# Twenty 512-column bf16 products put into the first slots of the second biased cross-attention

## The chip, the cores and the metric

The program runs on one core of one Trainium2 chip. The metric is the time of one execution in microseconds (us) of device time; lower is better. Engines are named as the profile names them: PE (TensorE, matrix products), PEld (its weight loads), DVE (VectorE), ACT (ScalarE), POOL (GpSimd), SP (SyncE, which only issues the transfers). PSUM has eight banks, numbered here as the kernel numbers them.

## The reference, cut to what matters

Four layers follow each other on an input x of 8 batches x 256 rows x 128 columns, each an attention to a 96-column context and a feed-forward part, added to x with a gate:

```python
x = x + tanh(g_ffn[1])   * _L1_ffn_ref(layernorm(x), ...)          # latent attention, then 4 experts
x = x + tanh(g_xattn[2]) * _L2_xattn_ref(layernorm(x), ctx, ...)   # 16 heads of 8 columns

# inside _L2_xattn_ref, for each of 8 batches and 16 heads
q  = (x @ Wq.T + bq).reshape(b, l, h, dh)
kv = (y @ Wkv.T + bkv).reshape(b, m, h, 2 * dh)
k, v = kv[..., :dh], kv[..., dh:]
att = softmax(einsum('blhd,bmhd->blmh', q, k) / sqrt(dh), axis=2)
out = einsum('blmh,bmhd->blhd', att, v)
```

The place of the change is where the experts of the second layer end (`m1` in the kernel) and the attention of the third layer (`x2`) begins.

## The kernel before, in words

Every layer is a set of programs, one for each engine, written as Python generators. Each engine runs its instructions strictly in the order in which they were issued; engines meet only at semaphores. The function `in_turn` weaves `m1`, `x2` and the layers behind them by advancing their generators in a fixed pattern: the last batch of the experts is laid beside the first slots of `x2` (`alongside(m1, x2, 6)`), and then `x2` runs on its own for a while.

`x2` and the very first layer `x0` share one body, `cross_attention_programs`. Only `x2` gets `wo`, so `wo is not None` means `x2`. Its work is cut into slots. `slots(3)` counts from three batches before the first: slot index (b + 3) x 16 + n stands for batch b and head n. The pipeline is skewed. In each slot PE runs `pe_score_pair`:

- two products of 32 rows x 128 columns x 256 columns (line 513, `banks<-x_kT,x_qT`) which give the scores of one head in the form from which DVE takes the row maxima (line 527, `x_minus_max`). They use banks 0 and 1 in turn, and from the third head on a pair waits until DVE has read the bank two heads earlier. This work starts at slot 26.
- two products of the same size (line 519, `banks<-x_qT,x_kT`) which give the transposed scores for the exponential on ACT (line 535). They use banks 2 and 3 (`ST0` = 2) and are issued only from slot 48 on, when batch 0 is reached and its maxima have been placed beside the queries.

Between the pairs stand, by the slot's n: the key and value product (line 747, n = 0), the turn of the normalised rows (757, n = 1), the query product (762, n = 4), the turn of the keys (266, n = 6), of the queries (266, n = 8) and of the queries with their maxima (266, n = 13). The turns wait for POOL, which splits the values into bf16 parts. From slot 55 on every fourth slot has the mixing products (552), 16 passes in f32. So slots 26 to 47 have pairs for the maxima alone, and banks 2 and 3 lie idle in them; the experts wrote them last, and their readers are done before these slots.

The experts' last products on PE are those of line 2194 (`banks<-w_f_w,m_hiddenT`), the addition of their last result is DVE's L2118 and L2137.

Of the kernel before, what the change touches and what calls it, by code (L numbers as in the profile page):

```python
# [31 lines left out]
SMAX0, ST0, OUT0, MISC = 0, 2, 4, 6  # L32
# [218 lines left out]
H, DH, E = 16, 8, 32  # L251
# [91 lines left out]
def alive(b):  # L343
    return 0 <= b < B


def slots(lead):

    for i in range(-lead * H, (B + 1) * H + 1):
        yield i // H, i % H  # L350


def scored(b, n):

    return (b + 1, n + LAG) if n + LAG < H else (b + 2, n + LAG - H)


def mixed_at(b, n):

    i = b * H + n - MIX_SLOT  # L360
    if i % HG == 0 and alive(i // H):
        return i // H, (i % H) // HG
    return None
# [93 lines left out]
def pe_turn_k(K, pe, s, h, b):  # L457
    pe.wait_ge(s["v"].sem, s["v"].after(b))
    pe.wait_ge(s["ke"].sem, s["ke"].after(b))
    pe_turn_heads(K, pe, h["ke"], b % 2, h["misc"]).then_inc(s["kT_ps"].sem, 1)  # L460


def pe_turn_q(K, pe, s, h, b):
    pe.wait_ge(s["qe"].sem, s["qe"].after(b))
    pe_turn_heads(K, pe, h["qe"], b % 2, MISC + 1).then_inc(s["qT_ps"].sem, 1)
# [21 lines left out]
    K.nc.vector.tensor_copy(h["qT"][:, b % 3].rearrange("p g n -> p (g n)"), K.PS[:, h["misc"] + 1, :].bitcast(BF16)).then_inc(s["qmT"].sem, 1)  # L487


def head_strip(n):  # L490
    return n // HG, slice(E * (n % HG), E * (n % HG + 1))


def pe_score_pair(K, pe, s, h, b, n):


    nc = K.nc
    c, m = scored(b, n)
    if alive(c):
        if m == 0:  # L500
            pe.wait_ge(s["kT"].sem, s["kT"].after(c))
            pe.wait_ge(s["qT"].sem, s["qT"].after(c))
        if (c, m) >= (0, 2):
            pe.wait_ge(s["smax"].sem, s["smax"].after(c, m - 1))
    if alive(b):
        if n == 0:
            pe.wait_ge(s["qmT"].sem, s["qmT"].after(b))
        if (b, n) >= (0, 2):
            pe.wait_ge(s["p"].sem, s["p"].after(b, n - 1))
    for t in range(T):  # L510
        if alive(c):
            g, r = head_strip(m)
            mm = nc.tensor.matmul(K.PS[:, SMAX0 + m % 2, t * S:(t + 1) * S], h["qT"][r, c % 3, g, t * P:(t + 1) * P], h["kT"][r, c % 3, g, :],  # L513
                                  start=True, stop=True)
            if t == T - 1:
                mm.then_inc(s["smax_ps"].sem, 1)
        if alive(b):
            g, r = head_strip(n)
            mm = nc.tensor.matmul(K.PS[:, ST0 + n % 2, t * S:(t + 1) * S], h["kT"][r, b % 3, g, t * P:(t + 1) * P], h["qT"][r, b % 3, g, :],  # L519
                                  start=True, stop=True)  # L520
            if t == T - 1:
                mm.then_inc(s["st_ps"].sem, 1)
# [15 lines left out]
def pe_mix_group(K, pe, s, h, b, g):  # L538


    nc = K.nc
    pe.wait_ge(s["p"].sem, s["p"].after(b, HG * (g + 1)))
    if b >= 1 and g == 0:
        pe.wait_ge(s["o"].sem, s["o"].after(b - 1, 1))
    if b >= 1 and g == 2:
        pe.wait_ge(s["o"].sem, s["o"].after(b - 1))
    if g == 0:
        pe.wait_ge(s["v"].sem, s["v"].after(b))
    for kt in range(T):
        for j in range(HG):  # L550
            n = g * HG + j
            mm = nc.tensor.matmul(K.PS[E * j:E * (j + 1), OUT0 + g // 2, (g % 2) * S:(g % 2 + 1) * S], h["ve"][:, b % 3, kt * H + n, :],  # L552
                                  h["p"][:, n % (2 * HG), kt * S:(kt + 1) * S], start=kt == 0, stop=kt == T - 1)
    mm.then_inc(s["mixed"].sem, 1)
# [16 lines left out]
def dve_normalise_half(K, dve, steps, s, h, b, half, gate):  # L571


    nc, hs = K.nc, slice(half * H // 2, (half + 1) * H // 2)
    dve.wait_ge(s["ob"].sem, s["ob"].after(b, half + 1))
    ob = K.PS[:, OUT0 + half, :].rearrange("p (i e) -> p i e", e=E)
    nc.vector.reciprocal(h["rec"][:, half], ob[:, :, DH]).then_inc(steps.sem, 1)
    dve.wait_ge(steps.sem, steps.next())
    o = h["o"][:, b % 2].rearrange("p (t h e) -> p t h e", t=T, e=DH)[:, :, hs]
    rec = h["rec"][:, half].unsqueeze(2).broadcast_to([P, H, DH])  # L580
    if gate is None:
        nc.vector.tensor_tensor(o, ob[:, :, 0:DH], rec, ALU.mult).then_inc(s["o"].sem, 1)
    else:
        nc.vector.scalar_tensor_tensor(o, ob[:, :, 0:DH], gate, rec, ALU.mult, ALU.mult).then_inc(s["o"].sem, 1)


def pe_keep_busy(K, h, b, bank):
# [5 lines left out]
def cross_attention_programs(K, ctx, name, layer, wq, wkv, loaded, mask=None, bias=None, wo=None, load_all=None, rows_done=None):  # L593
# [133 lines left out]
    def tensor(pe):  # L727
        inputs, more = loaded(name), loaded("more") if load_all is not None else None
        if rows_done is not None:
            yield  # L730
        pe.wait_ge(inputs[1], inputs[0])
        pe.wait_ge(scaled.sem, scaled.after(0))
        for b, n in slots(3):
            c = b + 2
            pe_score_pair(K, pe, s, h, b, n)
            group = mixed_at(b, n)
            if group:
                pe_mix_group(K, pe, s, h, *group)
            if n == 0 and alive(c):
                if c >= 1:  # L740
                    pe.wait_ge(s["kT"].sem, s["kT"].after(c - 1))
                if more is not None and c == 1:
                    pe.wait_ge(more[1], more[0])
                if c >= 4 and wo is not None:
                    pe.wait_ge(s["rows_out"].sem, s["rows_out"].after(c - 4))
                for t in range(T):
                    mm = nc.tensor.matmul(K.PS[:, MISC, t * 2 * D:(t + 1) * 2 * D], K.ctxT[0:keys, c * S + t * P:c * S + (t + 1) * P], wkv[:],
                                          start=True, stop=True)
                mm.then_inc(s["kv_ps"].sem, 1)
            if n == 1 and alive(c):  # L750
                if c >= 2:
                    pe.wait_ge(s["qmT"].sem, s["qmT"].after(c - 2))
                elif c == 1:
                    pe.wait_ge(s["qT"].sem, s["qT"].after(0))
                pe.wait_ge(s["xn"].sem, s["xn"].after(c))
                for t in range(T):
                    mm = nc.tensor.transpose(K.PS[:, MISC + 1, t * P:(t + 1) * P], K.norm["xn"][:, c % 2, t], K.ident[:])
                mm.then_inc(s["xnT_ps"].sem, 1)
            if n == 4 and alive(c):
                pe.wait_ge(s["xnT"].sem, s["xnT"].after(c))  # L760
                for t in range(T):
                    mm = nc.tensor.matmul(K.PS[:, MISC + 1, S + t * D:S + (t + 1) * D], K.norm["xnT"][:, c % 2, t * P:(t + 1) * P], wq[:],
                                          start=True, stop=True)
                mm.then_inc(s["q_ps"].sem, 1)
            if n == 6 and alive(c):
                pe_turn_k(K, pe, s, h, c)
            if n == 5 and alive(b - 1):
                pe_turn_out_half(K, pe, s, h, b - 1, 1)
            if n == 8 and alive(c):
                pe_turn_q(K, pe, s, h, c)  # L770
            if n == 9 and alive(b - 1) and wo is not None:
                pe.wait_ge(s["kT"].sem, s["kT"].after(min(c, B - 1)))
                pe.wait_ge(s["o"].sem, s["o"].after(b - 1))
                for t in range(T):
                    mm = nc.tensor.transpose(K.PS[:, MISC, t * P:(t + 1) * P], h["o"][:, (b - 1) % 2, t * P:(t + 1) * P], K.ident[:])
                mm.then_inc(s["woT_ps"].sem, 1)
            if n == 12 and alive(b - 1) and wo is not None:
                pe.wait_ge(s["woT"].sem, s["woT"].after(b - 1))
                for t in range(T):
                    mm = nc.tensor.matmul(K.PS[:, MISC, S + t * D:S + (t + 1) * D], h["oT"][:, 2, t * P:(t + 1) * P], wo[:],  # L780
                                          start=True, stop=True)
                mm.then_inc(s["wo_ps"].sem, 1)
            if n == 13 and alive(b + 1):
                pe_turn_q_and_max(K, pe, s, h, b + 1)
            if n == 14 and alive(b):
                pe_turn_out_half(K, pe, s, h, b, 0)
            if wo is None and alive(b):
                last = min(c, B - 1)
                if n in (9, 12):
                    pe.wait_ge(s["kT"].sem, s["kT"].after(last))  # L790
                    pe_keep_busy(K, h, b, MISC)
            yield

    return Programs(s, gpsimd, vector, scalar, tensor)


# [2655 lines left out]
```

## Time and profile before

| | us |
|---|---|
| median of 3 runs | 1411.42 |
| lowest, highest | 1410.58, 1417.65 |
| the profiled execution's own time | 1409.41 |
| its span, first to last instruction | 1407.6 |
| busy in the span: PE, PEld | 1233.6 (88%), 859.7 (61%) |
| busy: DVE, ACT, POOL | 823.7 (59%), 639.9 (45%), 575.4 (41%) |
| chain that ended last: PE, DVE, POOL, issue, ACT | 37%, 6%, 4%, 3%, 2% |
| mean granted TensorE clock | 0.925 of full speed |

The profiled execution spends 1.8 us outside its span and lies 2.0 us below the median of the runs. All rows below are from it, in us from the start of its span. PEclk is the share of full speed that TensorE was granted; it has two levels, 1.00 (2.4 GHz) and 0.50 (1.2 GHz), so a mean between them is a stretch with both. A PE record holds the streaming of its columns and some 0.17 us of latency behind it, so the durations of single products overlap; what a product takes on PE is better read from the start of one row to the start of the next.

### The profile page before, as it was taken

How to read it: one execution, taken by the hardware profiler on the slowest of the kernel's cores; microseconds unless marked ns; L12 is line 12 of the kernel's file. 1: busy time of each engine (PE TensorE's matmuls, PEld its weight loads, DVE VectorE, ACT ScalarE, POOL GpSimd, SP SyncE). 2: the span in 40 equal slices, each digit the busy share in tenths (PEclk: the TensorE clock that was granted, in tenths of full speed). 3: DMA queues.
4: the chain of work that ended last, by engine and by line, in shares of the span. 5: the costliest groups of instructions: out<-in, count | busy, mean ns of one | idle time of the engine just before them, and what ended most of it. 6: DMA issues, size and time to landing. Idle time of an engine off the chain costs nothing.

```text
span 1407.6 us, 26172 instructions
## 1 busy us (share of the span) xinstructions
PE 1233.6 (88%) x9536; PEld 859.7 (61%) x9547; DVE 823.7 (59%) x2600; ACT 639.9 (45%) x1310; POOL 575.4 (41%) x1098
## 2 busy tenths in 40 slices
PE   6898555799999979998999889989989899989897
PEld 3444222367778735554888644436877476878786
DVE  5788486465544268882566678844555443465654
ACT  1677453355454436664222257764223554332332
POOL 4343373766753486620443444432233782000000
PEclk9999865699999969998999869978999999999999
DMA  5000000000000040000000000003000000000001
GB/s 132 12 1 2 1 1 0 0 1 1 1 1 1 1 134 2 3 2 1 2 0 0 1 1 2 2 2 133 1 1 1 1 1 1 1 1 0 0 0 31
DMA packets 15335, 16.84 MB, mean 12 GB/s; under 512 B 6403, under 2 KB 12564, under 8 KB 14582
## 3 DMA queue, kind: packets, MB, share of 16 engines
q1 hardware_dynamic: 15222, 15.34, 3.6%
q8 instruction: 70, 1.15, 0.3%
q14 instruction: 43, 0.35, 0.1%
HBM read 14.28 MB, written 1.05 MB: 11 GB/s over the span
## 4 chain that ended last, share of the span: by engine, by line
PE 37%; DVE 6%; POOL 4%; issue 3%; ACT 2%; DVEq 0%; POOLq 0%; ACTq 0%
PE banks L3064 6%; PE banks L2446 4%; PE banks L3072 4%; PE banks L2194 3%; PE banks L2472 2%; PE banks L2810 2%; PE banks L2184 2%; PE banks L513 1%; PE banks L552 1%; PE banks L2781 1%; PE banks L2795 1%; PE banks L2857 1%; DVE x_resident L2137 1%; DVE f_hiddenT L3005 1%; DVE x_minus_max L527 1%
## 5 line engine op out<-in xcount | busy, mean ns | idle before, releaser
L527 DVE TENSOR_REDUCE x_minus_max<-banks 128x2 f32<-128x512 f32 x256 | 169.7, 686 | 54.0 <-PE banks L513 52.7
L535 ACT ACTIVATE x_probs<-banks 128x512 f32<-128x512 f32 x256 | 151.7, 601 | 88.9 <-PE banks L519 87.6
L513 PE MATMUL banks<-x_kT,x_qT 32*128 32x256 bf16 x512 | 103.7, 304 | 21.7 <-DVE x_minus_max L527 10.7
L3064 PE MATMUL banks<-xnT,w_f_w 128*128 128x256 f32 x512 | 119.8, 379 | 0.0
L519 PE MATMUL banks<-x_qT,x_kT 32*128 32x256 bf16 x512 | 99.1, 290 | 3.1 <-ACT x_probs L535 2.4
L3064 PEld LDWEIGHTS banks<-xnT,w_f_w 128*128 128x128 f32 x512 | 93.0, 190 | 10.3
L3039 ACT ACTIVATE f_gate<-banks 128x512 f32<-128x512 f32 x64 | 38.2, 597 | 127.6 <-PE banks L3064 127.6
L1797 DVE CUSTOM_DVE_ANT_0 x_work<-banks,hide_later_keys 128x128 f32<-128x128 f32 (+1 forms) x256 | 79.7, 352 | 24.3 <-PE banks L1910 22.8
L3005 DVE TENSOR_TENSOR f_hiddenT<-banks,f_gate 128x512 f32<-128x512 f32 x64 | 44.0, 688 | 70.9 <-ACT f_gate L3039 70.4
L3072 PE MATMUL banks<-w_f_w,f_hiddenT 128*128 128x128 f32 x512 | 69.6, 279 | 15.1 <-DVE f_hiddenT L3005 15.1
L513 PEld LDWEIGHTS banks<-x_kT,x_qT 32*128 32x128 bf16 x512 | 28.5, 95 | 86.7 <-DVE x_minus_max L527 52.4
L1841 ACT ACTIVATE x_work<-banks 128x384 f32<-128x384 f32 x128 | 62.4, 494 | 40.2 <-PE banks L1916 39.3
L3072 PEld LDWEIGHTS banks<-w_f_w,f_hiddenT 128*128 128x128 f32 x512 | 64.9, 191 | 21.3 <-DVE f_hiddenT L3005 19.4
L1216 DVE TENSOR_REDUCE x_minus_max<-banks 128x2 f32<-128x512 f32 x64 | 43.2, 685 | 58.0 <-PE banks L1473 58.0
L552 PE MATMUL banks<-x_probs,x_v_with_ones 128*32 128x256 f32 x1024 | 72.8, 405 | 0.6 <-ACT x_probs L535 0.6
L222 POOL TENSOR_TENSOR ln_var_eps<-ln_mean_var,eps_1e 128x2 f32<-128x2 f32 x8 | 1.6, 195 | 173.4 <-DVE ln_mean_var L202 173.4
L2155 ACT ACTIVATE m_hiddenT<-banks,w_f_b 128x256 f32<-128x256 f32 x64 | 26.8, 470 | 87.8 <-PE banks L2184 87.8
L2194 PE MATMUL banks<-w_f_w,m_hiddenT 128*128 128x128 f32 x512 | 62.4, 277 | 3.9 <-DVE m_hiddenT L2125 3.9
L1503 PEld LDWEIGHTS banks<-x_v_with_one,x_probs 128*128 128x128 f32 x512 | 60.4, 192 | 5.6 <-issue 5.6
L2194 PEld LDWEIGHTS banks<-w_f_w,m_hiddenT 128*128 128x128 f32 x512 | 59.4, 192 | 6.7 <-ACT m_hiddenT L2155 6.6
L2184 PE MATMUL banks<-m_rowsT,w_f_w 128*128 128x256 f32 x256 | 61.6, 390 | 0.0
L1503 PE MATMUL banks<-x_v_with_one,x_probs 128*128 128x65 f32 x512 | 61.1, 272 | 0.0
(511 smaller groups left out, 3068.9 us busy)
## 6 DMA issues: line engine op xcount, KB each, us to landing
w_f_w<-in_f_w SPq DMA_DIRECT2D x5, 1024.0 KB, 7.0
out<-x_resident SPq DMA_DIRECT2D x1, 1024.0 KB, 5.1
x_resident<-in_x SPq DMA_DIRECT2D x1, 896.0 KB, 5.9
context_rows<-in_ctx SPq DMA_DIRECT2D x1, 768.0 KB, 4.9
contextT<-in_ctxT SPq DMA_DIRECT2D x1, 672.0 KB, 8.2
w_f_wg<-in_f_wg SPq DMA_DIRECT2D x1, 544.0 KB, 4.9
w_f_wu<-in_f_wu SPq DMA_DIRECT2D x1, 544.0 KB, 5.8
w_f_wd<-in_f_wd SPq DMA_DIRECT2D x1, 512.0 KB, 6.3
```

The lines of the kernel that those rows point to most:

```text
L513: mm = nc.tensor.matmul(K.PS[:, SMAX0 + m % 2, t * S:(t + 1) * S], h["qT"][r, c % 3, g, t * P:(t + 1) * P], h["kT"][r, c % 3, g, :], start ...
L519: mm = nc.tensor.matmul(K.PS[:, ST0 + n % 2, t * S:(t + 1) * S], h["kT"][r, b % 3, g, t * P:(t + 1) * P], h["qT"][r, b % 3, g, :], start=T ...
L527: K.nc.vector.tensor_reduce(h["nm"][:, b % 2, :, n], K.PS[:, SMAX0 + n % 2, :].rearrange("p (t n) -> p t n", t=T), AX_X, ALU.max, negate=T ...
L535: K.nc.scalar.activation(h["p"][:, n % (2 * HG)], K.PS[:, ST0 + n % 2, :], ACT.Exp).then_inc(s["p"].sem, 1)
L552: mm = nc.tensor.matmul(K.PS[E * j:E * (j + 1), OUT0 + g // 2, (g % 2) * S:(g % 2 + 1) * S], h["ve"][:, b % 3, kt * H + n, :], h["p"][:, n ...
L1503: mm = nc.tensor.matmul(K.PS[:, OUT0 + t, at:at + V1], p[:, (2 * c + j) % 4, kt * S + t * P:kt * S + (t + 1) * P], ve[:, b % 2, kt, 2 * c ...
L1797: ins = nc.vector.tensor_tensor_reduce(unused[:, m % 2, t, 0:w], K.PS[:, TOP + m % 2, t * P:t * P + w], hide[:, t, 0:w], -1.0, -HIDE, ALU. ...
L1841: nc.scalar.activation(h["p"][:, (b * H + n) % PROBS], K.PS[:, ST0 + n % 2, 0:WIDE], ACT.Exp).then_inc(s["p"].sem, 1)
L2184: mm = nc.tensor.matmul(K.PS[:, 2 * (e % 2) + c // 2, (c % 2) * S:(c % 2 + 1) * S], W["f1_w1"][:, (e * CE1 + c) * P:(e * CE1 + c + 1) * P] ...
L2194: mm = nc.tensor.matmul(K.PS[:, OUT0 + e % 2, t * D:(t + 1) * D], hT[:, e % 2, c, t * P:(t + 1) * P], W["f1_w2"][:, (e * CE1 + c) * D:(e * ...
L3064: mm = nc.tensor.matmul(K.PS[:, 2 * (e % 2) + k, c * S:(c + 1) * S], W[name][:, e * HE3 + c * P:e * HE3 + (c + 1) * P], K.norm["xnT"][:, u ...
L3072: mm = nc.tensor.matmul(K.PS[:, OUT0 + e % 2, t * D:(t + 1) * D], hT[:, e % 2, c, t * P:(t + 1) * P], W["f3_w2"][:, (e * CE3 + c) * D:(e * ...
```

## The change

`pe_hold_clock` issues a product of a full 128 x 128 identity in bf16 with 512 columns of a resident bf16 tile into one bank. It waits for nothing and signals nothing, and its result is never read. In `x2`, one such product into bank 2 is issued ahead of `pe_score_pair` in each of slots 28 to 47, so ahead of the pair's wait for the maxima. Nothing else is changed.

```diff
+def pe_hold_clock(K, bank, products):
+
+    for _ in range(products):
+        K.nc.tensor.matmul(K.PS[:, bank, :], K.identb[:], K.pick_pairs[:].rearrange("p c n -> p (c n)"), start=True, stop=True)
...
+HELD2 = 28, 48
...
         for b, n in slots(3):
             c = b + 2
+            if wo is not None and HELD2[0] <= (b + 3) * H + n < HELD2[1]:
+                pe_hold_clock(K, ST0, 1)
             pe_score_pair(K, pe, s, h, b, n)
```

First place, engine PE: the end of the experts and the first pairs, before. L2194 is an expert's second product, L266 the turns, L513 the pairs (two products a slot).

```order
L2194 MATMUL banks<-w_f_w,m_hiddenT 128x128 x8
L266 MATMUL banks<-identity_bf,x_q_expanded 128x128 x8
L513 MATMUL banks<-x_kT,x_qT 128x256 x14
L747 MATMUL banks<-w_x_wkv,contextT 128x256 x2
L513 MATMUL banks<-x_kT,x_qT 128x256 x2
L757 MATMUL banks<-identity,xn 128x128 x2
L513 MATMUL banks<-x_kT,x_qT 128x256 x6
```

The same place now; the pairs' line is 519, the key and value product's 758, the added product's 493.

```order
L2205 MATMUL banks<-w_f_w,m_hiddenT 128x128 x8
L266 MATMUL banks<-identity_bf,x_q_expanded 128x128 x8
L519 MATMUL banks<-x_kT,x_qT 128x256 x4
L493 MATMUL banks<-pick_pairs,identity_bf 128x512
L519 MATMUL banks<-x_kT,x_qT 128x256 x2
L493 MATMUL banks<-pick_pairs,identity_bf 128x512
L519 MATMUL banks<-x_kT,x_qT 128x256 x2
L493 MATMUL banks<-pick_pairs,identity_bf 128x512
L519 MATMUL banks<-x_kT,x_qT 128x256 x2
L493 MATMUL banks<-pick_pairs,identity_bf 128x512
L519 MATMUL banks<-x_kT,x_qT 128x256 x2
```

The first two pairs (slots 26 and 27) still stand together; from the third on each pair has a full-array product ahead of it.

Second place, engine PE: the last of these slots and the first with transposed scores (L519), before.

```order
L513 MATMUL banks<-x_kT,x_qT 128x256 x4
L266 MATMUL banks<-identity_bf,x_q_expanded 128x128 x8
L513 MATMUL banks<-x_kT,x_qT 128x256 x10
L266 MATMUL banks<-identity_bf,x_q_expanded 128x128 x8
L513 MATMUL banks<-x_kT,x_qT 128x256 x5
L519 MATMUL banks<-x_qT,x_kT 128x256
```

The same place now (L525 are the transposed scores); the last added product is that of slot 47.

```order
L519 MATMUL banks<-x_kT,x_qT 128x256 x2
L493 MATMUL banks<-pick_pairs,identity_bf 128x512
L519 MATMUL banks<-x_kT,x_qT 128x256 x2
L493 MATMUL banks<-pick_pairs,identity_bf 128x512
L519 MATMUL banks<-x_kT,x_qT 128x256 x2
L493 MATMUL banks<-pick_pairs,identity_bf 128x512
L519 MATMUL banks<-x_kT,x_qT 128x256 x2
L493 MATMUL banks<-pick_pairs,identity_bf 128x512
L519 MATMUL banks<-x_kT,x_qT 128x256 x2
L266 MATMUL banks<-identity_bf,x_q_expanded 128x128 x8
L493 MATMUL banks<-pick_pairs,identity_bf 128x512
L519 MATMUL banks<-x_kT,x_qT 128x256 x2
L493 MATMUL banks<-pick_pairs,identity_bf 128x512
L519 MATMUL banks<-x_kT,x_qT 128x256 x3
L525 MATMUL banks<-x_qT,x_kT 128x256
```

No instruction of another engine is added or moved.

## Rows read from the trace of the kernel before

**Rows 1.** The page, part 2, 40 equal slices: TensorE clock in tenths.

```profile
PEclk9999865699999969998999869978999999999999
```

**Rows 2.** Windows: span, then PE, PEld, DVE, ACT, POOL busy, PEclk, DMA share, GB/s.

```profile
797.00:800.00 3.00, 1.17 (x8) 0.36 (x8) 2.44 (x4) 0.00 (x0) 1.72 (x3) 1.00 0.00 0
800.00:803.00 3.00, 2.65 (x8) 1.20 (x9) 2.70 (x5) 0.00 (x0) 0.00 (x0) 0.54 0.00 0
803.00:806.00 3.00, 3.00 (x11) 1.00 (x10) 0.82 (x2) 1.04 (x3) 1.28 (x2) 0.50 0.00 0
827.00:830.00 3.00, 3.00 (x26) 0.91 (x27) 0.94 (x3) 1.84 (x3) 2.78 (x6) 0.50 0.02 5
```

**Rows 3.** Timeline, PE, where the expert layer ends: start, duration (us), work, idle before.

```profile
796.24 0.62 PE L266 MATMUL banks<-identity_bf,x_q_expanded 128*128 128x128 bf16 x8 [0.42 <-POOL x_q_expanded L428]
797.81 0.40 PE L513 MATMUL banks<-x_kT,x_qT 32*128 32x256 bf16 x4 [0.95 <-DVE x_qT L482]
798.97 0.39 PE L513 MATMUL banks<-x_kT,x_qT 32*128 32x256 bf16 x2 [0.76 <-DVE x_minus_max L527]
799.57 0.39 PE L513 MATMUL banks<-x_kT,x_qT 32*128 32x256 bf16 x2 [0.21 <-DVE x_minus_max L527]
800.17 1.20 PE L513 MATMUL banks<-x_kT,x_qT 32*128 32x256 bf16 x4 [0.21 <-DVE x_minus_max L527]
```

**Rows 4.** Timeline, PE, later in the same stretch.

```profile
802.07 2.08 PE L747 MATMUL banks<-w_x_wkv,contextT 97*128 97x256 f32 x4
804.08 0.60 PE L513 MATMUL banks<-x_kT,x_qT 32*128 32x256 bf16 x2
804.62 0.69 PE L757 MATMUL banks<-identity,xn 128*128 128x128 f32 x2
...
816.41 0.61 PE L513 MATMUL banks<-x_kT,x_qT 32*128 32x256 bf16 x4
818.48 0.37 PE L513 MATMUL banks<-x_kT,x_qT 32*128 32x256 bf16 x1 [1.47 <-DVE x_qT L487]
```

**Rows 5.** Waits of PE, 797 to 819 us: total us, times, longest.

```profile
PE banks L513 <- DVE x_minus_max L527: 2.1, 6, 0.8
PE banks L513 <- DVE x_qT L487: 1.5, 1, 1.5
PE banks L513 <- DVE x_qT L482: 0.9, 1, 0.9
PE banks L513 <- issue: 0.3, 1, 0.3
```

**Rows 6.** Timeline, DVE, first row maxima.

```profile
798.22 4.65 DVE L527 TENSOR_REDUCE x_minus_max<-banks 128x2 f32<-128x512 f32 x7 [0.56 <-PE banks L513]
```

**Rows 7.** Timeline, PE, other 512-column bf16 products, in two other layers.

```profile
52.56 0.39 PE L590 MATMUL banks<-x_kT 128*128 128x512 bf16 x1
52.88 0.28 PE L513 MATMUL banks<-x_kT,x_qT 32*128 32x256 bf16 x1
...
188.03 1.91 PE L1008 MATMUL banks<-f_w_ternary,f_rowT 128*128 128x512 bf16 x4
189.74 1.06 PE L1023 MATMUL banks<-f_w_ternary,f_hiddenT 128*128 128x128 bf16 x8
```

**Rows 8.** Windows of 3 us at two other places: 920 to 926, and 674 on.

```profile
920.10:923.10 3.00, 1.78 (x24) 0.64 (x24) 2.90 (x10) 2.29 (x5) 0.35 (x1) 1.00 0.00 0
923.20:926.20 3.00, 1.73 (x11) 0.78 (x12) 2.50 (x5) 1.58 (x3) 1.14 (x2) 0.50 0.00 0
674.30:677.30 3.00, 1.09 (x6) 0.61 (x4) 0.13 (x1) 0.84 (x2) 2.94 (x8) 1.00 0.01 3
```

**Rows 9.** Windows, three rounds of 16 slots (a row starts at each L747).

```profile
802.07:819.02 16.95, 14.25 (x69) 6.63 (x68) 12.24 (x23) 2.45 (x5) 6.93 (x13) 0.50 0.00 0
819.02:837.45 18.43, 17.05 (x153) 8.21 (x151) 12.43 (x24) 11.60 (x22) 7.74 (x15) 0.68 0.00 1
837.45:853.97 16.52, 15.49 (x179) 7.84 (x177) 13.43 (x28) 12.18 (x24) 7.76 (x15) 1.00 0.01 2
```

## The prediction

> **What bounds the kernel now.** I read the slices of the page first. The reader is to see that the granted TensorE clock is at full speed for most of the span, and that its 23rd and 24th slices (35.2 us each, 774 to 845 us) have 8 and 6 tenths, one dip of several [rows 1]. Next I took windows of 3 us around the place of the change. Up to 800 us the clock is 1.00, the next window has 0.54, and from 803 on it is 0.50; at 827 to 830 it is still 0.50, the last such window before it comes back at about 831 [rows 2]. So about 31 us of the third attention's start run at 1.2 GHz. Then the timeline of PE: before the fall it is idle for 0.42, 0.95, 0.76, 0.21 and 0.21 us between small pieces of work [rows 3], in all it is busy for 1.17 of the 3.00 us ahead of 800 [rows 2], and what it does there are pairs that use 32 of the 128 rows. Behind the fall PE is nearly always busy, 3.00 of 3.00 us in 803 to 806, and the clock stays low all the same [rows 2]. A full PE record is therefore no guard by itself.
>
> The waits of PE tell what else paces it between 797 and 819 us: 2.1 us in six waits for the row maxima on DVE, 1.5 us for the turned queries with their maxima, 0.9 us for the turned queries, 0.3 us for nothing shown [rows 5]. While only pairs are issued, one starts each 0.60 us (798.97, 799.57, 800.17) [rows 3], which is DVE's pace through the maxima, since DVE takes seven maxima there in 4.65 us without a gap [rows 6]. Elsewhere in the stretch PE is the bound: the key and value product takes PE from 802.07 to 804.08 [rows 4], all at half speed.
>
> **The change part by part.** Nothing is removed or moved. 20 products of 512 columns through the whole array are added, each ahead of a pair's wait. They wait for nothing. What each costs on PE I take from other 512-column bf16 products. At full clock one that stands between pairs takes 0.32 us (52.56 to 52.88). At half clock four dense ones take 1.71 us (188.03 to 189.74), 0.43 us each [rows 7].
>
> *Do they keep the clock up?* This decides the sign. Of the 20, the one of slot 28 can run right behind the first four products at about 798.2, that of slot 29 behind the pair of 798.97, and that of slot 30 behind the pair of 799.57. The gaps of 0.42 and 0.95 us lie ahead of all of them, so the products cannot touch these [rows 3]. Three records of about 0.39 us are thus added ahead of 800.2: PE would be busy for about 1.17 + 2 x 0.39 = 1.95 (two whole ones lie before 799.6, the third ends at 800) to 2.3 of 3.00 us. Stretches like this stand in the trace with both endings. At 920 to 923 PE is busy for 1.78 us, mostly with narrow products, and the next window is at 0.50; at 674 to 677 it is busy for only 1.09 us, but with f32 products through the whole array, and the clock stays at 1.00 [rows 8]. Ours would be a mixture. I hold it likelier that the clock falls at about 800 as before, because the empty 1.4 us ahead stay empty, and that is my forecast; the other outcome is the first rival.
>
> *What they cost at half clock.* Slots 31 to 47 then lie in the slow stretch, 17 products. Lower bound for one, 0.43 us, the dense price. Upper bound, 0.43 + (0.32 - 0.21) = 0.54 us: the one between pairs at full clock takes 0.11 us more than its 0.21 us of columns (half of 0.43), and I let this come on top [rows 7]. I take 0.50, nearer to the second, since these stand between pairs too. A pair and what follows it take 0.54 us (804.08 to 804.62) [rows 4]. A slot with a pair alone thus needs 1.04 us of PE, where DVE's pace is 0.60: PE becomes the bound in every one of them. 17 x 0.50 = 8.5 us. Against it stand the idle times that the added work fills. Of the waits for maxima, 2.1 - 0.76 - 0.21 - 0.21 = 0.9 us come behind 800.2 [rows 3, 5], and 0.3 us wait for nothing shown; these go. Of the 1.47 us before the pair of 818.48 [rows 4] DVE's reading of a maximum and its copy stay in the chain, and about 0.9 us go since DVE has caught up by then. 8.5 - 0.9 - 0.3 - 0.9 = 6.4 us. With 0.43 and all of the idle time since 800.2 filled (0.9 + 0.3 + 1.5 = 2.7) it is 4.6; with 0.54 and only 1.2 filled it is 8.0. The last product is issued in slot 47, and no engine waits for one. What follows, slots 48 on, comes later by the whole sum, the return of the clock too, since it comes behind the first mixing products (827 and on). PE is the bound from there on (15.49 of 16.52 us [rows 9]), so nothing gives the delay back.
>
> The first three products, at full clock, cost nothing: 0.21 us of columns and 0.11 beside a pair fit in the 0.60 us between two pairs.
>
> *A rule that speaks against the change.* The row of 816.41 has two pairs, four products, in 0.61 us at half clock [rows 4], where two pairs one after the other would need 0.54 more: they lie beside each other in the array. The Trainium skill, in "TensorE: Matmul & The Clock Gate", part 3 (packing small matmuls), says that products in different row groups run at the same time; one that takes every row group can run beside none, and so splits such pairs. By this rule the added product would cost up to 0.43 us more at each place where two pairs still meet; for two such places the sum would be 7.3 us. I leave it out of the sum, since DVE paces the pairs at most places.
>
> The sum is made against the profiled execution: 1409.4 + 6.4 = 1415.8 us. The median of the runs lies 2.0 us above that execution, so 1417.8 us is what I expect of a median.
>
> **The rivals.**
>
> *The clock stays up.* The same rounds at full clock: the round of 802.07 takes 16.95 us now. It cannot be shorter than DVE's 12.24 us, and at the ratio of span to DVE work of a round at full clock (16.52 / 13.43 = 1.23) it would take 15.1; the middle is 13.7, a gain of 3.3. The round of 819.02 takes 18.43; by the same two bounds 12.43 and 15.3, the middle 13.9, a gain of 4.5 [rows 9]. The added products at full clock come to 0.32 us a slot beside a pair of 0.21 to 0.31, 0.6 us, hardly over DVE's 0.60, and some 0.4 us behind the longer pieces of work. -3.3 - 4.5 + 0.4 = -7.4 us: 1404.0 us, 5 to 9 us below the median before. For it: three full-array products are added just where PE was emptiest, and from slot 31 on they double PE's work per slot. Against it: the gaps ahead of them.
>
> *The clock falls, but comes back soon, or falls only later.* The added products raise what the array does in the slow stretch too, and the round could return to full clock after 3 to 7 us; or the clock holds to the gap of 1.47 us at slot 48 and falls there, where no product is added any more. Half of the gain against part of the cost: -4 to +2 us, 1407 to 1413 us. Against a quick return: 803 to 806 has PE at 3.00 of 3.00 and stays at 0.50 [rows 2], and every second piece of a slot would still be a narrow pair.
>
> *Slower by more.* The clock comes back today behind the first mixing products, between 830 and 833 us. The work arrives there later and at another spacing now, and the clock may stay low until the next mixing products. If the slow stretch lasts some 6 us of slots longer, PE does half of its work in them, +3. With the sum at its upper bound it is 8.0 + 3 = 11 us above, so 1422 us for the median. This decides if the slots behind 57 still run at 0.50.
>
> **How the numbers follow.** About 0.5% (7 us) is what a measurement of this kernel can tell from no change, so the limits are 1404.4 and 1418.5 us. The forecast, 4.6 to 8.0 us slower, has 0.42: 0.22 within, 0.20 above. The clock staying up has 0.30, of which 0.20 is below 1404.4 and 0.10 above it. The middle case has 0.15, with 0.04 faster and 0.11 within. Slower by more has 0.13, of it 0.12 beyond the limit. In sum faster 0.24, same 0.44, slower 0.32. The range has to take in the clock staying up, whose middle is 1404.0, and the upper bound with some of the last rival: 1402.5 to 1420.5 us. The forecast's own range is 1416.0 to 1419.4. That these cases lie on both sides also means that executions of the changed kernel may differ by up to 14 us from one another, if the clock falls in some and not in others; before, they lie 7 us apart.
>
> **What the profile would show.** For the forecast: the clock falls at about 800 us again, windows of 3 us between 803 and 833 have 0.50, the rows of the added products show about 0.60 us each (0.43 and the latency), the start of the key and value product of slot 48 comes 16.95 + 6 = 23 us after that of slot 32, and the waits for maxima in the stretch are near zero. For the first rival: PEclk 1.00 in 800 to 830, that distance about 14 us, and the round behind it about 14 us too. Wrong would be the cost of one product, if the stretch is at 0.50 and the distance is under 21 or over 25 us; wrong would be the whole forecast if the clock holds.

## The result, and the profile after

| | before | after |
|---|---|---|
| median, us | 1411.56 (20 runs) | 1421.61 (20 runs) |
| lowest, highest | 1405.02, 1449.84 | 1409.02, 1429.77 |
| after / before | | 1.0057, 95% interval 1.0035 to 1.0079 |
| the profiled execution's own time | 1409.41 | 1409.02 |

By the ratio the change costs 8 us (5 to 11) of 1411.4; a second set of executions of the same kernel, the first experiment below, gives 1.0038 (0.9998 to 1.0077). So the kernel became slower, by about the 0.5% that a measurement can tell. The forecast of 1417.8 us was made from a median before of 1411.4; the ratio carries that to 1419.5 us (1416.4 to 1422.6), inside the range of 1402.5 to 1420.5. The raw median, 1421.61, lies 3.8 us above the forecast and 1.1 us above the range. The ratio leaves out executions like that of 1449.84 us, more than 1.5% above the fastest of their kernel.

Each timed execution also has its mean granted clock. Of the 20 of the changed kernel, four have 0.925 to 0.927 and take 1409.0 to 1413.2 us; fifteen have 0.912 to 0.922 and take 1415.5 to 1428.3 us; one has 0.924 and takes 1429.77 us. The profiled one is of the first kind.

The profiled execution does not show the loss: at 1409.02 us it is the shortest of the 20. Times of one kernel spread over 20 us here, and the reason for a part of this is the subject of what follows. Its windows of 3 us, in the columns of [rows 2], at the first pairs and at slot 48:

```profile
802.11:805.11 3.00, 1.76 (x11) 0.64 (x11) 2.44 (x4) 0.00 (x0) 1.72 (x3) 1.00 0.00 0
805.11:808.11 3.00, 3.00 (x14) 1.30 (x14) 2.65 (x5) 0.00 (x0) 0.00 (x0) 1.00 0.00 0
818.00:821.00 3.00, 1.94 (x17) 0.94 (x18) 2.33 (x5) 0.00 (x0) 0.16 (x1) 1.00 0.00 0
821.00:824.00 3.00, 2.84 (x22) 1.28 (x21) 2.29 (x4) 1.83 (x4) 0.30 (x1) 0.95 0.00 0
824.00:827.00 3.00, 2.73 (x21) 1.71 (x22) 2.33 (x8) 2.13 (x6) 0.99 (x2) 0.50 0.03 5
```

The first two lines answer to 797 to 803 of before, apart from the added products (the whole place comes 5 us later here, since slow stretches in earlier layers, whose code is the same, lay differently). PE is busy for 1.76 of 3.00 us where it was 1.17, and the clock stays at 1.00. It falls only at 823.7 us, in the fourth line; in the third PE has 1.94 busy of 3.00, and the last product is issued there (819.38). The timeline of PE shows both places; columns as in [rows 3]:

```profile
803.24 0.39 PE L493 MATMUL banks<-pick_pairs,identity_bf 128*128 128x512 bf16 x1
804.07 0.39 PE L519 MATMUL banks<-x_kT,x_qT 32*128 32x256 bf16 x2 [0.44 <-DVE x_minus_max L533]
804.39 0.39 PE L493 MATMUL banks<-pick_pairs,identity_bf 128*128 128x512 bf16 x1
804.71 0.39 PE L519 MATMUL banks<-x_kT,x_qT 32*128 32x256 bf16 x2
...
819.38 0.39 PE L493 MATMUL banks<-pick_pairs,identity_bf 128*128 128x512 bf16 x1
819.71 0.39 PE L519 MATMUL banks<-x_kT,x_qT 32*128 32x256 bf16 x2
820.92 0.26 PE L519 MATMUL banks<-x_kT,x_qT 32*128 32x256 bf16 x1 [0.83 <-DVE x_qT L487]
```

The pair after the first added product still waits 0.44 us for a maximum (0.76 before). From then on pair and product follow each other without a wait, 0.32 us each, 0.64 a slot; before it was DVE's 0.60. At 820.92 stands the wait of slot 48, 0.83 us (1.47 before), and 2.8 us behind it the clock is gone. The three rounds of 16 slots, of which the second and third answer to the first two of [rows 9]; the first line is the round of slot 16, with the entry in it (13.74 us before):

```profile
793.43:806.95 13.52, 11.72 (x87) 8.55 (x85) 8.09 (x20) 3.18 (x7) 5.75 (x9) 1.00 0.00 1
806.95:821.25 14.30, 13.23 (x85) 5.76 (x84) 12.08 (x23) 2.45 (x5) 6.94 (x13) 1.00 0.00 0
821.25:839.59 18.34, 17.62 (x153) 8.03 (x151) 12.62 (x25) 11.56 (x22) 7.76 (x15) 0.63 0.00 1
```

13.52 + 14.30 + 18.34 = 46.2 us against 13.74 + 16.95 + 18.43 = 49.1 us before. In this execution the change thus gives 3.0 us. The remaining difference of the two profiled executions lies outside: 5.1 us lost ahead of the place, 2.5 us won behind it.

### The profile page after: what moved, and what is told of

The parts are those of the page before. It is cut to its first block, busy times and chain, and to the rows that moved or that the text cites. A ratio compares the mean times of both kernels' runs of the same rounds, so it can differ in the third digit from the quotient of the medians.

```text
span 1407.2 us, 26223 instructions
## 1 busy us (share of the span) xinstructions
PE 1243.8 (88%) x9567; PEld 861.4 (61%) x9567; DVE 823.5 (59%) x2600; ACT 640.5 (46%) x1310; POOL 576.8 (41%) x1098
## 4 chain that ended last, share of the span: by engine, by line
PE 37%; DVE 6%; POOL 4%; issue 3%; ACT 2%; DVEq 0%; POOLq 0%; ACTq 0%
PE banks L3075 6%; PE banks L2457 4%; PE banks L3083 4%; PE banks L2205 3%; PE banks L2483 2%; PE banks L2821 2%; PE banks L2195 2%; PE banks L558 1%; PE banks L519 1%; PE banks L2792 1%; PE banks L2806 1%; PE banks L2868 1%; DVE x_resident L2148 1%; DVE f_hiddenT L3016 1%; PE banks L2466 1%
## 5 line engine op out<-in xcount | busy, mean ns | idle before, releaser
L519 PE MATMUL banks<-x_kT,x_qT 32*128 32x256 bf16 x512 | 102.0, 296 | 16.6 <-DVE x_minus_max L533 8.3
L525 PE MATMUL banks<-x_qT,x_kT 32*128 32x256 bf16 x512 | 99.6, 291 | 2.2 <-ACT x_probs L541 1.7
L519 PEld LDWEIGHTS banks<-x_kT,x_qT 32*128 32x128 bf16 x512 | 28.2, 94 | 82.5 <-DVE x_minus_max L533 48.0
```

## The experiments

Theory: at the first pairs the clock is kept in some executions and lost in others; where it is lost, the products behind cost about 0.5 us each. Rival: the profile after is typical, and the kernel is longer for another reason. The experiments ran in three sets on three chips, and before was timed beside each: its medians are 1414.41 us (the changed kernel again, only the products behind the fall, the entry filled, entry and wait filled), 1410.36 us (the two and the one with memsets, only the entry filled) and 1411.92 us (half the columns, fewer products, narrow products). So ratios can be compared between sets, and raw medians only within one.

**The changed kernel again** (no edit).

> The changed kernel once more, for a second profiled execution and more times. Theory (the clock falls at the first pairs in most executions, and 17 added products then run at half clock): the profile has 0.50 from the first pairs on, the distance from the key and value product of slot 32 to that of slot 48 is 22 to 24 us (it is 16.95 in the profile before and 14.30 in the one profile after, which kept the clock), and the execution takes 1416 to 1424 us. Rival (the profile after is typical, and the median is longer for another reason): the distance is 14 to 15 us again and the time still lies near 1421 us. Median of all executions about 1421 us under both.

Measured: median 1419.95 us, ratio 1.0038 (0.9998 to 1.0077), profiled execution 1409.01 us. The profile is the kind of the first one again, against the expectation of the theory; rounds:

```profile
793.54:807.06 13.52, 11.39 (x86) 8.54 (x85) 8.09 (x20) 3.18 (x7) 5.75 (x9) 1.00 0.01 1
807.06:821.36 14.30, 13.08 (x84) 5.76 (x84) 12.08 (x23) 2.45 (x5) 6.95 (x13) 1.00 0.00 0
821.36:837.98 16.62, 15.01 (x153) 7.14 (x151) 12.44 (x25) 11.49 (x22) 7.77 (x15) 0.79 0.00 1
```

44.4 us in all. The clock came back sooner behind slot 48, at 830.6 us and not at 837.4 (mean 0.79 in the third round in place of 0.63). Two profiles with the clock kept, two medians near 1420 us. But the times side with the theory: the profiled execution has the highest mean clock of the set, 0.930, and the median of the mean clocks is 0.917, in the first set too. The profiled executions are no fair sample, and the typical one had to be made visible in another way.

**Only the products behind the fall.** The first three products are taken out, so that nothing helps at the entry.

```diff
-HELD2 = 28, 48
+HELD2 = 31, 48
```

> Products only in slots 31 to 47 (17 in place of 20): the first three, which run ahead of the fall, are taken away. Theory: the clock now falls in every execution as in the kernel before, and the 17 products cost 0.4 to 0.55 us each at half clock: 1411.5 + 6 to 8 us, a median of 1418 to 1421 us, and the distance from slot 32's to slot 48's key and value product is 22 to 24 us in the profile. There is no execution as short as 1409 us. Rival (the products' cost is hidden behind DVE and the extra time of the changed kernel comes from elsewhere): a median within 2 us of the kernel before and a distance of about 17 us.

Measured: median 1418.2 us, ratio 1.0025 (0.9989 to 1.0061), lowest 1413.76. The clock fell at 801.2 us; rounds:

```profile
789.29:803.79 14.50, 11.48 (x84) 8.31 (x83) 8.34 (x20) 3.18 (x7) 5.75 (x9) 0.91 0.01 1
803.79:826.89 23.10, 22.34 (x83) 8.28 (x83) 12.81 (x22) 2.45 (x5) 7.00 (x13) 0.50 0.00 0
826.89:845.31 18.42, 17.01 (x152) 8.19 (x150) 12.43 (x24) 11.60 (x22) 7.77 (x15) 0.68 0.00 1
```

56.0 us against 49.1: the products cost 6.9 us where the clock is lost, 6.2 of them in the round of slot 32. A round is cut at its key and value product, behind the slot's own pair, so this one holds the products of slots 33 to 47, 15 of the 17. All of this was as expected. The ratio alone gives 3.5 us (-1.6 to 8.6), which holds the 6.9 but does not show it.

**The changed kernel, moved by 1 and by 2 us.** One or two memsets of 1024 columns on DVE, 0.91 us each, stand ahead of the experts' first work, to delay what follows. The edit with one; the other has `for j in range(2)` and `hT[:, j]`.

```diff
+        for _ in range(1):
+            nc.vector.memset(hT[:, 0].rearrange("p c n -> p (c n)"), 0.0)
```

> The changed kernel with one memset of 1024 columns on DVE ahead of the experts' first work, where nothing else runs: everything behind it comes about 1 us later. Two profiled executions of the changed kernel had the clock fall only at 823.7 us, and lay at 1409.0 us; its median is 1420 to 1421.6. Theory (where the clock can fall differs from execution to execution against the program, and in most the entry with the first pairs loses it): with the program moved, the clock falls at or just behind the first pairs, the 16 rounds from slot 32 to slot 48 take 22 to 24 us in place of 14.3, each added product takes about 0.5 us, and the execution lies at 1416 to 1424 us. Rival (the fall belongs to the slot-48 wait, and the long executions come from some other place): 14.3 us again, and the time is 1409 + 1 us.

> As the one before with two memsets, so moved by about 2 us. Theory: the same fall at the first pairs is likely here too (one of the two should show it), rounds of 22 to 24 us, 1416 to 1425 us. Rival: 14.3 us and 1411 us.

Measured: 1413.56 and 1421.76 us, one execution each; the first is below the 1416 to 1424 us expected. Both lose the clock at the entry, at 800.8 and 809.0 us. Rounds of the first, then of the second:

```profile
789.75:804.94 15.19, 13.07 (x86) 8.64 (x86) 8.42 (x20) 3.18 (x7) 5.75 (x9) 0.86 0.01 1
804.94:828.05 23.11, 22.35 (x84) 8.28 (x84) 12.80 (x22) 2.45 (x5) 6.99 (x13) 0.50 0.00 0
828.05:846.21 18.16, 16.24 (x152) 7.81 (x150) 12.35 (x24) 11.71 (x22) 7.77 (x15) 0.72 0.00 1
```

```profile
797.10:811.71 14.61, 12.49 (x87) 8.62 (x86) 8.36 (x20) 3.17 (x7) 5.73 (x9) 0.91 0.01 1
811.71:834.81 23.10, 22.34 (x83) 8.30 (x83) 12.79 (x22) 2.45 (x5) 6.97 (x13) 0.50 0.00 0
834.81:853.20 18.39, 16.98 (x152) 8.19 (x150) 12.42 (x24) 11.60 (x22) 7.74 (x15) 0.68 0.00 1
```

56.5 and 56.1 us, 7.3 and 7.0 us more than before. With the same instructions in x2, the round of slot 32 is 14.30 or 23.11 us long, by the clock alone.

That the memsets did this is not shown. They start only at 661.8 and at 666.4 us, and the executions differed before: over 495 to 560 us the mean clock is 0.68 in the profile of the changed kernel, 0.76 in the first of these and 0.63 in the second. So the round of slot 16 does not start 1 and 2 us later than the 793.43 of the changed kernel, but at 789.75 and at 797.10, 3.7 us earlier and 3.7 later. They are two more executions with the same x2, which lay elsewhere.

The timeline of PE and its waits (columns as in [rows 5]) in the first:

```profile
803.33 0.60 PE L519 MATMUL banks<-x_kT,x_qT 32*128 32x256 bf16 x2
803.87 0.61 PE L493 MATMUL banks<-pick_pairs,identity_bf 128*128 128x512 bf16 x1
804.41 0.60 PE L519 MATMUL banks<-x_kT,x_qT 32*128 32x256 bf16 x2
```

```profile
PE banks L519 <- DVE x_qT L487: 0.4, 1, 0.4
PE banks L519 <- issue: 0.4, 1, 0.4
```

An added product takes 0.54 us from start to start (803.87 to 804.41), a pair 0.54, a slot 1.07 to 1.08. No wait for a maximum is left; PE is busy for 22.35 of 23.11 us. The 0.4 us of "issue" is no idle time either: that round has 15 weight loads of added products and only 14 records of the products, and the missing one is that between the turn of 814.82 and the pair of 816.21.

**Half the columns.** The kernel with products in slots 31 to 47, each of 256 columns.

```diff
-        K.nc.tensor.matmul(K.PS[:, bank, :], K.identb[:], K.pick_pairs[:].rearrange("p c n -> p (c n)"), start=True, stop=True)
+        K.nc.tensor.matmul(K.PS[:, bank, 0:2 * P], K.identb[:], K.pick_pairs[:, 0:2].rearrange("p c n -> p (c n)"), start=True, stop=True)
```

> As c_late (products in slots 31 to 47 only, so behind the fall), with 256 columns in place of 512. Theory (each product costs its columns at half clock, 0.43 us for 512, plus a fixed 0.11, and PE is the bound in every slot): 0.21 us less for each of 16 products in the round of slot 32: 23.11 - 3.4 = 19.7 us, up to 0.5 us more where a wait comes back; the median 3 to 4 us below that of c_late. Rival (the cost is in splitting the pairs, whatever the width of what stands between them): 22 to 23 us.

Measured: median 1416.27 us, ratio 1.0023 (0.9992 to 1.0054). The clock fell at 800.6 us. Round of slot 32, and two of its rows:

```profile
802.83:822.95 20.12, 19.51 (x85) 8.28 (x84) 12.80 (x22) 2.45 (x5) 6.99 (x13) 0.50 0.00 0
```

```profile
801.11 0.39 PE L493 MATMUL banks<-pick_pairs,identity_bf 128*128 128x256 bf16 x1
801.43 0.60 PE L519 MATMUL banks<-x_kT,x_qT 32*128 32x256 bf16 x2
```

20.12 us, 3.0 less than with 512 columns for 15 products (the expectation counted 16), and 0.32 us for one product (801.11 to 801.43). Halving the columns takes 0.54 - 0.32 = 0.22 us from a product; a fixed 0.11 stays. The medians do not show it: 3 to 4 us less were expected, and the two ratios, from two sets, are 1.0023 and 1.0025.

**The entry filled.** More products where PE waits ahead of the pairs of slots 26 and 28.

```diff
 HELD2 = 28, 48
+ENTRY2 = {26: 4, 28: 2}
...
             c = b + 2
-            if wo is not None and HELD2[0] <= (b + 3) * H + n < HELD2[1]:
+            i = (b + 3) * H + n
+            if wo is not None and i in ENTRY2:
+                pe_hold_clock(K, ST0, ENTRY2[i])
+            if wo is not None and HELD2[0] <= i < HELD2[1]:
                 pe_hold_clock(K, ST0, 1)
```

> The changed kernel with four more products ahead of the pair of slot 26, where PE waits 0.95 us for the turned queries, and two more ahead of that of slot 28, where it waits 0.76 us. Theory (the empty stretch ahead of the first pairs makes the clock fall): with it filled the clock stays at 1.00 through the slots with products in nearly all executions; the distance from slot 32 to slot 48 is 14 to 15 us, the median 1404 to 1412 us, held back by a fall at the 0.8 us wait before slot 48, behind the last product, as in the profile after. The six products cost 0 to 0.8 us. Rival (the narrow pairs make it fall, gap or not): the clock falls within the slots with products, 1421 us or more.

Measured: median 1409.3 us, ratio 0.9970 (0.9939 to 1.0002), highest 1413.84, which is lower than 10 of the 12 times of the changed kernel in the same set (median 1419.95). The mean clocks are 0.922 to 0.933, the middle ones 0.926 and 0.927, against 0.917. In the profile the clock kept its 1.00 through the entry and the products and fell at 822.2 us, behind slot 48. Rounds:

```profile
793.42:806.94 13.52, 12.96 (x93) 8.96 (x92) 8.10 (x20) 3.18 (x7) 5.75 (x9) 1.00 0.00 1
806.94:821.24 14.30, 12.71 (x83) 5.76 (x84) 12.07 (x23) 2.45 (x5) 6.95 (x13) 1.00 0.00 0
821.24:838.46 17.22, 14.63 (x152) 7.17 (x151) 12.53 (x25) 11.66 (x22) 7.77 (x15) 0.80 0.01 2
```

45.0 us. The six products cost nothing: the round of slot 16 is 13.52 us with and without them. This profile lies where that of the changed kernel lay (793.42 and 793.43), and there the clock was kept without them too; so it is the twelve times and their clocks that show what the filling does, and not the profile.

**Only the entry filled**, nine products in slots 26 to 30 and none behind.

```diff
-HELD2 = 28, 48
+ENTRY2 = {26: 4, 28: 3, 29: 1, 30: 1}
...
-            if wo is not None and HELD2[0] <= (b + 3) * H + n < HELD2[1]:
-                pe_hold_clock(K, ST0, 1)
+            i = (b + 3) * H + n
+            if wo is not None and i in ENTRY2:
+                pe_hold_clock(K, ST0, ENTRY2[i])
```

> Only the entry is filled: nine products ahead of the pairs of slots 26, 28, 29 and 30, none later. Theory (a clock that is kept at the entry is lost in the bare pairs right behind it, and at half clock no product is left to cost anything): the fall comes 1 to 7 us later than in the kernel before, the round of slot 32 takes 15 to 17 us, the median is 0 to 3 us below the kernel before. Rival (it is the entry gap alone that loses the clock): the round takes 13 to 14.3 us and the median is 5 us or more below the kernel before.

Measured: median 1412.37 us, ratio 1.0010 (0.9988 to 1.0032), where 0 to 3 us below before were expected: no gain is seen. The clock outlived the entry and fell at 809.9 us, in the bare pairs:

```profile
793.17:806.58 13.41, 12.45 (x90) 8.78 (x89) 7.98 (x20) 3.17 (x7) 5.73 (x9) 1.00 0.01 1
806.58:821.67 15.09, 12.54 (x70) 5.92 (x69) 12.34 (x23) 2.45 (x5) 6.92 (x13) 0.61 0.00 0
821.67:840.09 18.42, 17.12 (x152) 8.20 (x150) 12.42 (x24) 11.60 (x22) 7.75 (x15) 0.67 0.00 1
```

46.9 us. Counted from the start of the queries' turn ahead of the first pairs, the fall comes after 8.8 us here and after 4.0 before. In the changed kernel, whose entry lay at the same place with fewer products in it, it came after 22.3. So the entry is not the only place that loses the clock; the bare pairs behind it do it too, and products in them hold it.

**Entry and the wait of slot 48 filled.** The kernel with the filled entry, and ten more products behind slot 47.

```diff
+THROUGH2 = {48: 3, 49: 1, 50: 1, 51: 1, 52: 1, 53: 1, 54: 1, 56: 1}
...
+            if wo is not None and i in THROUGH2:
+                pe_hold_clock(K, OUT0 + 1, THROUGH2[i])
```

> As the one with the filled entry, and ten more products in slots 48 to 56 in bank 5 (idle until slot 63), three of them ahead of the pair of slot 48 and its wait. Theory: both places at which the clock falls are filled, it stays at 1.00 from the experts to the mixing products: distance of slot 32 to 48 14 to 15 us, of slot 48 to 64 14 to 16 us (18.43 before), median 1402 to 1407 us, 5 to 9 us below the kernel before. Rival (PE is the bound behind slot 48, so ten products of 0.32 us there cost as much as the clock gives): 1408 to 1413 us.

Measured: median 1405.25 us, ratio 0.9931 (0.9900 to 0.9962), mean clocks 0.925 to 0.935. Rounds, and the windows at slot 48:

```profile
792.68:806.21 13.53, 12.97 (x93) 8.97 (x92) 8.10 (x20) 3.18 (x7) 5.75 (x9) 1.00 0.00 1
806.21:820.50 14.29, 13.46 (x85) 5.96 (x86) 12.06 (x23) 2.45 (x5) 6.95 (x13) 1.00 0.00 0
820.50:836.85 16.35, 14.12 (x158) 6.72 (x157) 12.51 (x25) 11.63 (x22) 7.78 (x15) 1.00 0.01 2
```

```profile
817.25:820.25 3.00, 2.44 (x19) 1.14 (x21) 2.32 (x5) 0.00 (x0) 0.17 (x1) 1.00 0.00 0
821.00:824.00 3.00, 3.00 (x23) 1.12 (x24) 1.86 (x4) 1.94 (x6) 0.74 (x2) 1.00 0.00 0
```

The clock is 1.00 in all of it: 44.2 us, 4.9 less than before. PE is busy for 2.44 us in the first of these windows, which answers to 818 to 821 of the changed kernel, with 1.94. The ratio says 10 us (5 to 14); where it has more than the 4.9 from is open.

**The same, moved** by one memset.

> The kernel with the filled entry and the ten products behind slot 48, moved by one memset. Theory (no place is left there in which the clock can fall, wherever the program lies): rounds of 14.3 and 16.4 us again, clock 1.00 from the experts to the mixing products, and 1 us more than before it: a median of 1404 to 1409 us. Rival (its 14.3 us was luck as in the profile of the changed kernel): a fall within 800 to 835 us and 1412 us or more.

Measured: median 1403.38 us (7 runs), ratio 0.9947 (0.9924 to 0.9971). Rounds:

```profile
788.63:802.14 13.51, 12.95 (x92) 8.96 (x91) 8.09 (x20) 3.18 (x7) 5.73 (x9) 1.00 0.01 1
802.14:816.43 14.29, 13.47 (x86) 5.97 (x87) 12.08 (x23) 2.45 (x5) 6.93 (x13) 1.00 0.00 0
816.43:832.75 16.32, 14.11 (x158) 6.71 (x157) 12.50 (x25) 11.63 (x22) 7.75 (x15) 1.00 0.01 2
```

The clock is kept here too, with the round of slot 16 starting at 788.63 us, within 1.1 us of where the changed kernel with the same memset lost it (789.75). The other profiles with a filled entry, which all kept the clock through it, start that round at 792.7 to 794.5, where two profiles of the changed kernel kept it without filling. So this is the one profile that tells filling from place. The median is below the 1404 to 1409 us expected.

**Fewer products behind slot 47:** `THROUGH2 = {48: 2, 50: 1, 52: 1}`.

> The filled kernel with four products behind slot 48 in place of ten: two ahead of the wait of slot 48, one each in slots 50 and 52. Theory: the wait is still filled, so the clock mostly stays at 1.00, and six products fewer take up to 6 x 0.32 us less of PE: round of slot 48 in 14.6 to 16.4 us, median 1403 to 1406 us. Rival (the ten were all needed): a fall behind slot 48 and 1407 to 1411 us.

Measured: median 1406.77 us, ratio 0.9961 (0.9934 to 0.9987), 0.8 us above the 1403 to 1406 expected; the clock stayed at 1.00, and the round of slot 48 took 15.8 us in place of 16.35. Its interval overlaps that of the version with ten; which is better is not settled.

**Narrow products.** The kernel with ten products behind slot 47 and all of its added products made 32 rows high.

```diff
-        K.nc.tensor.matmul(K.PS[:, bank, :], K.identb[:], K.pick_pairs[:].rearrange("p c n -> p (c n)"), start=True, stop=True)
+        K.nc.tensor.matmul(K.PS[:, bank, :], K.identb[0:E, :], K.pick_pairs[0:E].rearrange("p c n -> p (c n)"), start=True, stop=True)
```

> The filled kernel (e_through) with every added product made narrow: 32 rows of the array in place of 128, the same 512 columns, count and places. Theory (what the array does, rows and all, keeps the clock, and narrow pairs and narrow products do not): the clock falls at the first pairs as in the kernel before, though PE's record is about as full as in e_through; round of slot 32 at 0.50 and 20 to 23 us, median 1413 to 1422 us. Rival (what counts is that PE has no gap): clock 1.00 through, rounds of 14.3 and 16.4 us, 1405 us.

Measured: median 1419.19 us, ratio 1.0029 (0.9994 to 1.0065), profiled execution 1423.23 us. Windows and rounds:

```profile
797.00:800.00 3.00, 2.65 (x19) 0.92 (x17) 2.41 (x5) 0.00 (x0) 1.93 (x3) 1.00 0.00 0
800.00:803.00 3.00, 2.79 (x13) 1.14 (x11) 2.80 (x5) 0.00 (x0) 0.00 (x0) 0.55 0.00 0
```

```profile
802.29:820.70 18.41, 18.41 (x87) 8.07 (x86) 12.34 (x23) 2.45 (x5) 6.99 (x13) 0.50 0.00 0
820.70:843.99 23.29, 23.00 (x158) 10.13 (x157) 12.97 (x24) 11.72 (x22) 7.82 (x15) 0.50 0.01 1
```

PE's record is busy for 2.65 of the 3.00 us ahead of 800, and the clock falls at 800.3 us all the same. The changed kernel kept it at this place with 1.76 busy (its window of 802.11), and the kernel with the same products wide kept it with 2.86 (801.15 to 804.15 there). Here the clock does not come back before 851.5 us. How full PE's record is does not decide; products through all rows of the array kept the clock, narrow ones did not. This profile starts its round of slot 16 at 788.53, beside the 788.63 of the kernel that kept the clock with wide products.

## Why the prediction was right, point by point

- *The clock falls at the first pairs as before, in most executions.* Shown as one of two outcomes. The rounds of the two executions with memsets are 56.5 and 56.1 us, those of the other two 46.2 and 44.4. By the prediction's own sign ("wrong would be the whole forecast if the clock holds") the profile that came with the result spoke against it. That the first kind is the commoner one is inferred: the mean clocks of the timed executions have a median of 0.917 where the two profiled ones have 0.927 and 0.930, and with the entry filled both the low clocks and the long times are gone. No profile of a typical timed execution exists.
- *The number.* Part of it is luck. The forecast's 6.4 us are borne out by the rounds, but a single execution that loses the clock at the entry took 1413.56 us and another 1421.76, by what happened elsewhere. The range was wide enough for both outcomes.
- *The empty 1.4 us ahead of the first product decide, together with the pairs.* Both halves are borne out, the second better. With the entry filled and the products kept the median fell from 1419.95 to 1409.3 us within one set; with the entry filled alone the fall came 8.8 us behind the queries' turn in place of 4.0. But the gap does not decide by itself: the unfilled entry kept the clock in two profiles of four. That the kind of product matters more than how full PE is stood in [rows 8], with one stretch at 1.78 us busy that lost the clock and one at 1.09 that kept it; the narrow products showed it.
- *PE's busy time with three products, 1.95 to 2.3 of 3.00 us.* It is 1.76: the records overlap, and the sum took them whole.
- *0.50 us for a product at half clock.* It is 0.54 between lone pairs, the stated upper bound: 0.43 of columns and 0.11 beside the pair, by the row of L590 [rows 7]. The half-size products confirm both parts. The sum of 6.4 us came out as 6.9 to 7.3 us, and the distance from slot 32 to slot 48, forecast as 23 us, as 23.11. That distance was reckoned with nearly the whole sum, but only 15 of the 17 products lie in it; the higher price makes up for it.
- *The waits it fills.* The 0.9 us for maxima went whole, as forecast, and so did the 0.3 us for nothing shown (what the waits call "issue" now is a product without a record). Of 1.47 us at slot 48, 0.4 are left (1.1 filled, 0.9 forecast).
- *The first three products cost nothing.* True where they ran at full clock: a slot takes 0.64 us there and not 0.60, and the 13.52 us of the first round are no more than before. In the first execution with a memset the fall came earlier against the program, one of the three ran behind it, and the round of slot 16 took 15.19 us (14.61 in the second, where all three ran ahead of it; 14.50 in the kernel with products from slot 31 on).
- *The rule on products side by side.* By this rule (the Trainium skill, "TensorE: Matmul & The Clock Gate", part 3) the sum would have been 7.3 us, and 6.9 to 7.3 were measured; but the price of 0.54 instead of 0.50 accounts for 0.7 us over the 17 products alone, so the sum does not separate the two. The rows do, at the pairs of slots 37 and 38 and what stands around them, before and in the first execution with a memset:

```profile
807.16 1.22 PE L762 MATMUL banks<-w_x_wq,xnT 128*128 128x128 f32 x4
808.32 0.76 PE L513 MATMUL banks<-x_kT,x_qT 32*128 32x256 bf16 x4
809.01 1.03 PE L266 MATMUL banks<-identity_bf,x_k_expanded 128*128 128x128 bf16 x8
...
811.63 1.22 PE L773 MATMUL banks<-w_x_wq,xnT 128*128 128x128 f32 x4
814.82 1.03 PE L266 MATMUL banks<-identity_bf,x_k_expanded 128*128 128x128 bf16 x8
```

  The stretch took 1.85 us (807.16 to 809.01), with the two pairs beside each other, and takes 3.19 with their two products (811.63 to 814.82): 0.67 us a product and not 0.54. So the trace agrees with the rule, at 0.26 us for this place where the prediction put up to 0.43.
- *The first rival, the clock stays up, at -7.4 us.* The mechanism exists but the gain was taken too large: with the clock at 1.00 throughout, the three rounds give 4.9 us (5.5 with fewer products). The round of slot 32 took 14.3 us where 13.7 was assumed, and that of slot 48 15.8 to 16.4 (with four and ten products added in it) where it was 13.9. The mean of two bounds was too low for the second; that DVE's busy time, the lower bound, leaves out much work of PE is a likely reason and was not tested.
- *The middle rival*, a fall only at the wait of slot 48, is what both profiles of the changed kernel without memsets show: -3.0 us in the three rounds, within its -4 to +2, and -4.7, beyond it.
- *Where the raw median goes beyond.* A slow stretch at the entry explains 7 us. The medians differ by 10.0 us, the ratio says 8 (5 to 11), the second set 5 (0 to 11). Whether there is more than the 7 us in it is open. Nor does the clock at this place explain all of the spread: the kernel with products from slot 31 on, which cannot keep the clock by products at the entry, has times near 1414 us at a mean clock of 0.924 and near 1420 us at 0.916, so other places lose it in some executions too. And one execution of the changed kernel took 1429.77 us with a mean clock of 0.924, several of before 1422.7 to 1422.8 us with 0.927 to 0.928, above those near 1411; the cause of these is not known.

## What to carry to other kernels

In this kernel filler products held the clock reliably only when they also stood in the gap ahead of the narrow stretch and in the wait behind it; filler that started behind the gap gave two outcomes, and was dearest in the one that it was meant to prevent (0.54 us each against 0.32). Try it ahead of the wait where PE idles, end it where dense work begins, and make it as wide as the array.

One profile of such a kernel can show the rarer outcome: compare its time and its mean clock with those of the timed executions first, and take further profiles, of variants that differ ahead of the place, to see the other.

## What the runs showed of the hardware

- The same stretch of PE work took 14.3 us at 1.00 and 23.1 us at 0.50, a factor of 1.62 and not 2, since 14.3 us are set in part by DVE, which is busy for 12.08 of them.
- PE busy for 2.65 of 3.00 us with products of 32 rows lost the clock (at 800.3 us); PE busy for 1.76 of 3.00 us at the same instructions, with a mix of 32-row pairs and products through all 128 rows, kept it, in two of four profiled executions of the changed kernel and its copies with memsets; at 2.86 with wide products it was kept.
- PE busy for 22.35 of 23.11 us, with wide products and narrow pairs in turn, did not bring the clock back from 0.50.
- At half clock a product of 512 columns through the whole array, between pairs of 32 rows, takes 0.54 us from start to start, one of 256 columns 0.32; beyond its columns it takes 0.11 us at both levels of the clock. Narrow ones of 512 columns cost far less there, since they can start with a pair (both at 808.97 us there): the round of slot 32 took 18.41 us with them, 23.1 with wide ones and 16.95 with none.
- With the same instructions in x2, the clock fell at the first pairs in two profiled executions and 18 to 19 us of program time later, behind the wait of slot 48, in two others. They differed in where slow stretches lay hundreds of us earlier.
